# The last rows of a fused attention and expert layer: another engine for a copy, and two tiles handled one by one

### Which function is being tuned?

```python
def out_proj(attn):
    o = jnp.einsum('bhij,bhjd->bhid', attn, v)
    return o.transpose(0, 2, 1, 3).reshape(B, S, Dm) @ Wo.T
...
attn = (1.0 - blend) * std_out + blend * gsa_out
...
x = x + attn + ffn          # x: 1024 x 256
```

### What does the change do?

ScalarE instead of DVE copies the turned rows from PSUM in both halves. The last `out` of two tiles becomes two `tile` tasks: each multiplies one tile, adds its 256 columns, and is followed by a store of 128 KB, so that there are five stores instead of four.

```diff
-        END = [("rowsh", 0), ("oTh", 1), ("out", (TC, 1)), ("rowsh", 1), ("out", (TC + 2, 1))]
+        END = [("rowsh", 0), ("oTh", 1), ("out", (TC, 1)), ("rowsh", 1), ("tile", TC + 2), ("tile", TC + 3)]
...
-        BY_ACT = ("feat1", "hT", "shT")
+        BY_ACT = ("feat1", "hT", "shT", "rowsh")
...
-            for g, n in ((NG - 1, 0), (NG - 1, 2), (NG, TC), (NG, TC + 2)):
+            for g, n in ((NG - 1, 0), (NG - 1, 2), (NG, TC)):
                 sp.wait_ge(aux_free, place(g, ("out", (n, 2 if n < TC else 1)))[2])
                 sp.dma_start(out[n * P:(n + 2) * P, :].rearrange("(n p) d -> p n d", p=P), acc[:, n:n + 2, :]).then_inc(y_out, 16)
-            sp.wait_ge(y_out, 16 * 4)
+            for n in (TC + 2, TC + 3):
+                sp.wait_ge(aux_free, place(NG, ("tile", n))[2])
+                sp.dma_start(out[n * P:(n + 1) * P, :], acc[:, n, :]).then_inc(y_out, 16)
+            sp.wait_ge(y_out, 16 * 5)
...
+            for kind, a in END:
+                if kind == "rowsh":
+                    bank, count, _ = place(NG, (kind, a))
+                    act.wait_ge(aux_full, count)
+                    A(oT[:, 1, CH + 2 * a * P:CH + 2 * (a + 1) * P], ps[:, bank, 0:2 * P], ACT.Copy).then_inc(half_free, 1)
...
+                elif kind == "tile":
+                    pe.wait_ge(half_free, place(NG, ("rowsh", 1))[2])
+                    ins = M(b[:, 0:D], oT[:, 1, a * P:(a + 1) * P], wt[:, 3, 1, :], start=True, stop=True)
...
-                            pe.wait_ge(aux_free, place(NG, ("rowsh", half))[2])
+                            pe.wait_ge(half_free, place(NG, ("rowsh", half))[2])
...
-                if kind in ("feat1", "square", "p0", "p1", "weights", "hT", "shT"):
+                if kind in ("feat1", "square", "p0", "p1", "weights", "hT", "shT", "rowsh"):
                     return
...
-                elif kind == "rowsh":
-                    V.tensor_copy(oT[:, 1, CH + 2 * a * P:CH + 2 * (a + 1) * P], b[:, 0:2 * P]).then_inc(aux_free, 1)
+                elif kind == "tile":
+                    tt(acc[:, a, :], b[:, 0:D], acc[:, a, :], ALU.add).then_inc(aux_free, 1)
+                    dve.wait_ge(aux_free, count)
```

### Where does the old version spend its time?

One profiled execution on the slowest core, in us unless ns is written; L12 is line 12 of the kernel. 1 busy time (PEld: TensorE's weight loads), 2 busy tenths in 40 slices (PEclk: granted clock), 3 DMA queues, 4 the chain that ended last, 5 costly groups with the idle time before them and its releaser, 6 DMA issues.

```text
span 342.4 us, 6091 instructions
## 1 busy us (share of the span) xinstructions
PE 309.8 (90%) x2064; PEld 159.4 (47%) x2064; DVE 236.4 (69%) x735; ACT 201.1 (59%) x300; POOL 39.6 (12%) x59
## 2 busy tenths in 40 slices
PE   0799898899689999999999999999999989999894
PEld 0546633233334445455545554555444544445362
DVE  3948796589988769775775577666955667567424
ACT  1588359766646576656465547465564646647740
POOL 7300000000020000111111111111110023433000
PEclk9999999999989999999999999999999999999999
DMA  7413355234136403554555656654554333222011
GB/s 239 149 23 65 57 88 114 50 68 69 27 63 159 98 5 58 128 143 127 134 141 141 153 133 144 149 137 129 135 145 132 51 58 90 63 62 63 2 61 61
DMA packets 25790, 33.54 MB, mean 98 GB/s; under 512 B 4636, under 2 KB 18556, under 8 KB 25756
## 3 DMA queue, kind: packets, MB, share of 16 engines
q1 hardware_dynamic: 24056, 28.85, 36.6%
q0 software_dynamic: 1536, 4.20, 4.3%
q10 hardware_dynamic: 164, 0.07, 0.1%
HBM read 16.15 MB, written 4.26 MB: 60 GB/s over the span
## 4 chain that ended last, share of the span: by engine, by line
PE 73%; SPq 9%; DVE 9%; ACT 4%; issue 2%; DMA 2%; DVEq 0%
PE ps L1072 19%; PE ps L1042 9%; PE ps L988 9%; PE ps L1054 8%; PE ps L997 7%; PE ps L950 7%; SPq L507 4%; SPq L522 3%; PE ps L861 2%; PE ps L1027 2%; ACT arena_p L829 2%; PE ps L1001 2%; SPq L519 2%; DVE ps L1359 2%; PE ps L871 2%
## 5 line engine op out<-in xcount | busy, mean ns | idle before, releaser
L829 ACT ACTIVATE arena_p<-ps 128x1024 f32<-128x1024 f32 (+1 forms) x192 | 147.4, 808 | 44.0 <-PE ps L1054 28.4
L1359 DVE CUSTOM_DVE_ANT_0 ps<-ps,mask_r 128x128 f32<-128x128 f32 (+3 forms) x128 | 61.4, 504 | 17.7 <-PE ps L950 16.5
L1072 PE MATMUL ps<-arena_p,v_full 128*32 128x512 f32 (+3 forms) x768 | 72.3, 495 | 0.0
L1042 PE MATMUL ps<-stage 98*128 98x512 bf16 (+1 forms) x192 | 50.9, 330 | 5.7 <-ACT arena_p L829 3.4
L950 PE MATMUL ps<-stage 96*128 96x512 bf16 (+3 forms) x160 | 49.3, 344 | 5.8 <-DVE mx L1359 3.5
L1391 DVE TENSOR_REDUCE mx<-ps 128x1 f32<-128x512 f32 x64 | 43.9, 686 | 11.2 <-PE ps L950 10.6
L1054 PE MATMUL ps<-stage 98*128 98x512 bf16 (+1 forms) x192 | 45.4, 326 | 0.1
L611 POOL DMA_INDIRECT wt<-xn_scratch,ids_sb x16 | 15.3, 954 | 221.7 <-PE ps L976 97.1
L1072 PEld LDWEIGHTS ps<-arena_p,v_full 128*32 128x32 f32 x768 | 20.2, 110 | 34.5 <-issue 30.0
L950 PEld LDWEIGHTS ps<-stage 96*128 96x128 bf16 x160 | 15.0, 96 | 35.8 <-issue 26.2
L997 PE MATMUL ps<-arena_o,small 88*128 88x256 f32 x96 | 26.2, 395 | 2.4 <-ACT small L841 0.9
(11 more groups left out here) (199 smaller groups left out, 371.4 us busy)
## 6 DMA issues: line engine op xcount, KB each, us to landing
w_sb<-in_w_dram SPq DMA_DIRECT2D x16, 352.0 KB
stage<-split SPq DMA_DIRECT2D x48, 96.0 KB
stage<-split SPq DMA_DIRECT2D x96, 32.0 KB
stage<-split SPq DMA_DIRECT2D x48, 64.0 KB
arena_o<-in_w_dram SPq DMA_DIRECT2D x16, 176.0 KB
ye_scratch<-wt SPq DMA_DIRECT2D x16, 128.0 KB, 1.9
stage<-split SPq DMA_DIRECT2D x32, 48.0 KB
acc<-in_x_dram SPq DMA_DIRECT2D x2, 512.0 KB, 5.3
```

The costliest lines, as they stand in the source:

```text
L829: A(to, ps[:, 1 + 2 * s:3 + 2 * s, off:CH], ACT.Exp, scale=SCALE).then_inc(done, 1)
L1042: ins = M(b[:, off:CH], ks[:, pr, h, (jb + s) * P:(jb + s + 1) * P], qs[:, pr, h, ic * CH + off:(ic + 1) * CH], start=True, stop=not diag)
L1072: ins = M(ps[c:c + 2 * HD, 0, off:CH], v_full[:, jb + s, g * GH + h, :], of, start=jb + s == 0, stop=end or last, skip_group_check=last an ...
L1359: return V.tensor_tensor_reduce(row, row, mask_r[:, CH - row.shape[1]:CH], 1.0, NEG, ALU.add, ALU.max, to)
```

### How long did it take before?

| | before |
|---|---|
| median of 3 runs (lowest to highest) | 342.87 us (342.5 to 343.34) |
| the profiled execution's own time | 344.22 us |
| its span in the profile | 342.4 us |
| PE, DVE, ACT, POOL busy | 90%, 69%, 59%, 12% |
| mean granted clock of TensorE | 0.993 |
| chain that ended last, by engine | PE 73%, SP's queue 9%, DVE 9%, ACT 4% |

### What happened to the run time?

About level: a run takes 0.42% less time than it did.

| | before | changed |
|---|---|---|
| median of 12 runs (lowest to highest) | 342.02 us (341.42 to 343.34) | 340.73 us (339.98 to 342.9) |
| ratio, with its 95% interval | | 0.9958 [0.9941, 0.9975] |
| the profiled execution's own time | 344.22 us | 341.17 us |
| its span | 342.4 us | 339.4 us |

The changed kernel is faster, by 1.3 us in the medians and 1.4 us by the ratio. That is 0.42% with an interval of 0.25% to 0.59%, so it is clear of zero, but not clear of the 0.3% that the prediction took as its bound. The three runs of the kernel before that were known at the prediction had a median of 342.87; nine more of the same program brought it to 342.02.

A forecast was written before the change was run, and what follows sets the result against it. The prediction took one serial chain of waits to set the end in the last 9 us, with no engine full. Savings of 0.55 + 0.27 + 0.4 = 1.2 us, from 342.87, gave 341.65 us, range 341.1 to 342.4.

The forecast's parts named there:

- the 0.3% that the prediction took as its bound: Whole kernel: faster by over 0.3% (below 341.84 us) had a chance of 0.58, within 0.3% 0.38, slower 0.04.
- The copy no longer waits for DVE's add: Last turned rows: ScalarE copies them beside DVE's add, so the matmuls start near 337.50 instead of 338.05, saving 0.55 us.
- Two adds of 256 columns instead of one of 512: Behind the last matmuls: only 256 columns remain to add, 0.42 instead of 0.69 us, saving 0.27 us.
- The last store of 128 KB instead of 256: End of the kernel: the last store moves half the bytes, saving half its transfer time, some 0.4 us.
- The copy of the first half: First half's turned rows: this copy moves too, but its successor waits about as before, saving 0 to 0.05 us.
- The fear that the fifth store costs more than it gives: Last stores: the fifth's issue and fixed part queue behind the fourth's, giving about 343.1 us; slower had a chance of 0.04.

### Why the prediction had the mechanism right and the time wrong

The main cause of the gain is that the serial chain behind the last exponentials became shorter: its copy no longer waits for DVE, and its last add and last store are cut in half. From a mark ahead of it (the copy of the first half of the last sums) to the end of the execution, two traces of the kernel before took 9.96 and 10.05 us, and two of the changed kernel 8.90 and 8.93: 1.03 to 1.15 us less, with 0.05 us of rounding in each length. The timed ratios were 0.9958 [0.9941, 0.9975] and, in a second comparison, 0.9962 [0.9939, 0.9985]. The chain's gain alone would be a ratio of about 0.9967, inside both.

- **The copy no longer waits for DVE's add: predicted 0.55 us, measured 0.48 us.** With only ScalarE's copies put in, and the last two tiles still added and stored together, the last matmuls started 5.06 us after the mark instead of 5.61, exactly the 0.55 us. But the last add ended only 0.48 us earlier (6.96 instead of 7.44 us). Once the copy was gone from DVE, two waits stood between its two adds, for its own previous add and for TensorE. The wait for TensorE then became a semaphore instruction of its own in DVE's queue, and the add began 0.10 us after the matmuls' recorded end instead of 0.02. The Trainium skill, "Perfetto Trace Analysis", section "Identifying Dependency Chains", says that an instruction which waits for several engines may get such semaphore instructions ahead of it; this trace agrees, with its row of 0.02 us in DVE's queue just ahead of the add.
- **Two adds of 256 columns instead of one of 512: predicted 0.27 us, measured 0.19 to 0.25 us.** With the last two tiles handled one by one and DVE's copy kept, the last add ended 0.19 us earlier than before; put on top of ScalarE's copy, this split gave 0.25 us (6.71 instead of 6.96 us after the mark). The forecast took the second add to start as soon behind the matmuls as the single add had, 1.14 us after their start. In the changed kernel it started 1.23 us after it. The first add began 0.77 us after the matmuls' start, and its 0.42 us with the step behind it reached further than the second tile's matmuls, so that add didn't fit quite under them.
- **The last store of 128 KB instead of 256: predicted about 0.4 us, measured 0.37 us.** With both other parts in place and one store of 256 KB, the end came 2.56 us after the last add; with two stores 2.19 us. Over all eight traces it was 2.52 to 2.61 us behind 256 KB and 2.14 to 2.22 behind 128. Stores of 128 and 256 KB landed 1.7 and 2.1 us after their issue, so some 0.4 us belong to each 128 KB and about 1.3 us to neither, by the difference of the two. The Trainium skill, "DMA: Bandwidth & Descriptors", section "Anatomy of one DMA — SWDGE (gpsimd) path", splits a transfer in this way, into a fixed part and one that grows with the bytes; these stores agree in that half the bytes took well over half the time. The page's fixed part of about 2.0 us, given for DMAs issued by GpSimd, is more than these stores by SyncE took in all for 128 KB.
- **The copy of the first half: predicted 0 to 0.05 us.** The transposes that follow ended at 4.49 us after the mark in both kernels (336.93 and 334.99 us in the two traces), so moving it gave nothing in the chain.
- **The fear that the fifth store costs more than it gives didn't come true.** Both small stores landed in 1.7 us, and the issue of the first, 0.35 us long, was over when that of the second began, 0.45 us after it. The 343.1 us named for that case was not worked out from rows.

Together 1.22 us had been predicted, and the traces show 1.03 to 1.15. In ratios, 341.65 of 342.87 is 0.9964, and 0.9958 was measured. That these two lie so close is in part luck: every term of the sum came out somewhat smaller than predicted, and the timed gain somewhat larger than the chain shows.

**The step that failed is the level from which the sum was taken.** The 1.2 us were subtracted from 342.87, the median of three runs, and the range went down to 341.1 only. The kernel before had a median of 342.02 over 12 runs, and of 342.34 (35 runs) and 342.43 (23 runs) in two later comparisons. So 0.85 us of the 0.92 us by which 340.73 lies under 341.65 are that level. The prediction named the 0.8 us over which the three runs spread, but used the spread to hedge between faster and same, not to move the range down. On which side of the range's end a median falls is in part chance: the changed kernel timed a second time took 341.27 us, inside the range. How far one program wanders was visible in the profile too: the profiled execution alone took 344.22 us.

The rival reading, that the change also made the part ahead of the chain faster, comes from the 1.94 us by which the changed kernel's trace reached the mark earlier. The 1.94 us don't bear it out: the kernel before, run unchanged again, reached that mark at 329.65 us instead of 332.44, and the changed kernel at 330.50 and 328.77. In each pair the second trace was ahead by 1.90 and 0.78 us at the end of the first 16 matmuls of 128x512, and by another 0.89 and 0.95 us at the mark. Such differences within one program are larger than the one that is looked for. What stays open is some 0.2 to 0.4 us between the timed gain (1.3 to 1.4 us by the ratios) and that of the chain. It is within the intervals, so a gain of this size ahead of the chain is neither shown nor ruled out. The timed gains of the parts alone stay open as well: with ScalarE's copies alone the kernel took 0.9993 [0.9975, 1.0012] of the time before, with the last two tiles handled one by one alone 1.0006 [0.9985, 1.0027] and 0.9988 [0.9968, 1.0008] in two comparisons. The first of the latter two intervals just misses the 0.9982 that this kernel's chain asks for. What each part is worth is therefore shown by the traces' chains, not by the times.

### What carries over to other kernels?

At the end of a kernel, where one chain decides, look for an engine that stands in it twice in a row with independent work; hand one of the two to an idle engine, and cut the last add and the last store in half, since only the last piece is exposed. Count also the waits that meet at one instruction, as the one that comes last may have turned into an instruction of its own. When a gain is a few tenths of a per cent, measure it between two marks inside the trace, and centre a forecast on a level with its own uncertainty rather than on the median of three runs.

### What did the runs show of the hardware?

- The first 23 us of one and the same program wander by up to 1.9 us: in two traces of the kernel before the input landed after 5.81 and 5.24 us, and 16 projections of 128x512 took 7.97 and 6.87 us at a granted clock of 1.00 in both records. The changed kernel's two traces show 7.27 and 6.87 us for the same 16. In the slower traces the first of these matmuls have records of up to 1061 and 1041 ns and the later ones of 592: the full pace set in at a different moment. What sets that moment is not known from these records. From there to the mark before the last stage another 0.9 us of wandering came in, in both programs; it was not placed.
- The chain at the end, by contrast, repeats to 0.01 us up to the last add (7.44 twice, 7.25 twice, 6.71 twice).
- A wait in DVE's queue as an instruction of its own, when its signal is the last to come, starts the work behind it 0.10 us after the matmuls' recorded end, against 0.02 us without it.
- ScalarE's copy of 128x256 from PSUM took 0.38 to 0.39 us, DVE's 0.42, and both ended 0.14 us ahead of the matmul that used them.
- A store by SyncE from SBUF to DRAM landed 1.7 us after its issue with 128 KB and 2.1 to 2.2 us with 256 KB.
